# One block for all phases, earlier cross-attention loads and keys, and a reordered latent attention in an eight-phase transformer kernel

### What does this kernel compute?

```python
# x: (32, 64, 128); ctx: (32, 1601, 128); 16 heads of 8; every line adds to x
x = x + attention(norm(x), ctx[:, :64], causal)      # phase xattn0
x = x + state_space(layernorm(x))                    # phase ssm0
x = base + moe8(norm(attention over the batch axis)) # phases ffn0a, ffn0m
x = x + attention(layernorm(x), ctx)                 # phase xattn1, all 1601 keys
x = x + attention(layernorm(x), rope, alibi)         # phase attn1
x = base + moe4(norm(latent_attention(rmsnorm(x))))  # phases ffn1a, ffn1m

def latent_attention(x):                             # in ffn1a
    latent = layernorm(x @ Wdkv.T, ln_g, ln_b)       # 64 features
    k, v = latent @ Wuk.T, latent @ Wuv.T
    ...                                              # rope, causal softmax, @ Wo.T
```

### What was edited?

- All eight phases stand in one block. Cross attention takes a `Handoff` like the others; semaphores of phases that are over are cleared on GpSimd within a later phase (`retired`).
- Cross attention issues its weights and the context of the first two batches ahead of the last stores of the expert phase; the keys and values of batch 0 are projected ahead of the rows; the first spread query goes from GpSimd to VectorE; the row of ones in the key blocks is written once and copied by DMA instead of by two memsets.
- attn1 loads its weights once cross attention's last batch has begun its second pass of scores.
- The stage "latent" goes ahead of "scores", "norm_latent" and "turn_latent" come earlier; the latent rows' mean is taken out by centred weights, and the normalisation goes from VectorE to ScalarE.
- The state space phase stores its rows by position, and ffn0a loads whole tiles.
- The last chunk's stores of an expert phase are issued by the phase behind it.

The core of the diff, without the re-indentation, which makes most of its length:

```diff
 def attention_phase(...):
-        PIECES = P // B if by_position else 1
+        w_lat0 = sb("w_lat0", [P, 64]) if latent else None
+        lat_sum = sb("lat_sum", [P, 2]) if latent else None
-        xv = (tiles_by_position if by_position else tiles_by_batch)(x_in)
+        xv = tiles_by_batch(x_in)
...
             yield "turn", back, b + 1
             yield "bias", front, f
+            yield "latent", back, b + 1
             yield "scores", front, f
-            yield "latent", back, b + 1
             yield "stats", front, f + 1
+            yield "norm_latent", back, b + 1
             yield "turn_att", back, b
-            yield "norm_latent", back, b + 1
+            yield "turn_latent", back, b + 1
             yield "shift0", front, f
             yield "out", back, b
             yield "shift1", front, f
-            yield "turn_latent", back, b + 1
...
-                for q in range(PIECES):
-                    sp.dma_start(x_t[s][q * B:(q + 1) * B] if by_position else x_t[s][:],
-                                 xv[i * SLOTS + s, q] if by_position else xv[i * SLOTS + s]).then_inc(x_loaded[s], 16)
+                sp.dma_start(x_t[s][:], xv[i * SLOTS + s]).then_inc(x_loaded[s], 16)
...
             if before:
+                before.space_free(sp)
                 for dst, src in loads:
                     sp.dma_start(dst[:], src).then_inc(weights_loaded, 16)
...
+            def normalise_latent(i, g):
+                if latent:
+                    act.wait_ge(lat_rstd, i * GROUPS + g + 1)
...
+                    for s in slots_of(g):
+                        nc.scalar.activation(lat[s][:, 0:64], ps[s][:, 1, 3 * P:3 * P + 64], ACT.Identity,
+                                             scale=lat_r[g][:, s % GS:s % GS + 1]).then_inc(lat_ready, 1)
...
+            def center_weights(i, g):
+                if latent and i == 0 and g == 0:
+                    nc.vector.tensor_reduce(lat_sum[:, 0:1], w_lat[:], AX.X, ALU.add).then_inc(w_lat_steps, 1)
...
+                    nc.vector.tensor_tensor(w_lat0[:], w_lat[:], lat_sum[:, 1:2].broadcast_to([P, 64]),
+                                            ALU.subtract).then_inc(w_lat_steps, 1)

 def state_space_phase(...):
-        ov = out.rearrange("(i t p) d -> i p t d", t=TC, p=P)
+        ov = out.rearrange("(s i t b) d -> i b s t d", i=CH, t=TC, b=2)
...
             for c in range(CH):
                 sp.wait_ge(out_ready, c + 1)
-                sp.dma_start(ov[c], o[:, c].rearrange("p (t d) -> p t d", d=P)).then_inc(stored, 16)
+                for b in range(2):
+                    sp.dma_start(ov[c, b], o[b * S:(b + 1) * S, c].rearrange("p (t d) -> p t d", d=P)).then_inc(stored, 16)

 def cross_attention_phase(...):
+        def space_free(eng):
+            eng.wait_ge(second_in_psum, (B - 1) * NH + 1)
...
-                sp.dma_start(x_res[:, 0:TC], xv[0]).then_inc(x_loaded[0], 16)
+            for dst, src in first_loads:
+                sp.dma_start(dst[:], src).then_inc(kv_weights_loaded, 16)
+            sp.dma_start(c_t[0][:, 0:C_FIRST], ctx[:, 0, 0:C_FIRST]).then_inc(c_first_loaded, 16)
+            sp.dma_start(c_t[0][:, C_FIRST:KEYS], ctx[:, 0, C_FIRST:KEYS]).then_inc(c_loaded[0], 16)
                 for dst, src in loads:
                     sp.dma_start(dst[:], src).then_inc(q_weights_loaded, 16)
-                sp.dma_start(c_t[0][:], ctx[:, 0]).then_inc(c_loaded[0], 16)
-                for i in range(1, CH):
-                    sp.dma_start(x_res[:, i * TC:(i + 1) * TC], xv[i]).then_inc(x_loaded[i], 16)
-                sp.dma_start(c_t[1][:], ctx[:, 1]).then_inc(c_loaded[1], 16)
...
+            sp.dma_start(c_t[1][:], ctx[:, 1]).then_inc(c_loaded[1], 16)
+            before.finish_stores(sp)
+            for i in range(CH):
+                sp.dma_start(x_res[:, i * TC:(i + 1) * TC], xv[i]).then_inc(x_loaded[i], 16)
+            sp.wait_ge(zeroed, 4)
+            for par in range(2):
+                n = BLOCKS - 1 + par
+                sp.dma_start(k_block[par][MAX_ROW:KR, BLOCKS - n:BLOCKS].bitcast(F32),
+                             k_block[0][MAX_ROW:KR, 0:1].bitcast(F32).broadcast_to([PAIRS, n, KEYS])).then_inc(ones_loaded, 16)
...
-                nc.gpsimd.memset(k_block[0][MAX_ROW:KR].bitcast(F32), 1.0).then_inc(zeroed, 1)
+            nc.gpsimd.memset(k_block[0][MAX_ROW:KR, 0].bitcast(F32), 1.0).then_inc(zeroed, 1)
+            for c in range(NC):
+                keys_low(0, c)
+            for i in range(CH):
+                rstd_chunk(i)
...
+            dve.wait_ge(q_ready, 1)
+            nc.vector.tensor_tensor(q_bd_r[0][:].rearrange("p (h q) -> p h q", h=H), q_all[:, 0:S].unsqueeze(1).broadcast_to([P, H, S]),
+                                    head_mask[:].unsqueeze(2).broadcast_to([P, H, S]), ALU.mult).then_inc(q_first_spread, 1)
...
+            pe.wait_ge(kv_weights_loaded, 16 * len(first_loads))
+            pe.wait_ge(c_first_loaded, 16)
+            for c in range(NC):
+                keys_and_values(c)
+            before.psum_free(pe)
-                keys_and_values(0)
-                keys_and_values(1)
                 turn_rows(0)
-                keys_and_values(2)
                 queries(0)
                 for blk in range(BLOCKS):
                     query_copies(0, blk)
-                keys_and_values(3)

 def build(nc, dr, out):
-    end_phase(nc, sems)
-    cross_attention_phase(nc, dr, "xattn1", x_in=x3, out=x4)
-    sems = []
-    with nc.Block() as block:
+        x = cross_attention_phase(nc, block, f0.sems + e0.sems, "left", e0, dr, "xattn1", x_in=x3, out=x4)
```

More of the change, by code:

```diff
@@ L167, in attention_phase @@
         kept = sem("kept")
+        w_lat_steps = sem("w_lat_steps", latent)
         lat_in_psum = sem("lat_in_psum", latent)
@@ L832, in rows_stored, with move_chunk @@
             sp.wait_ge(stored, n // TC * 16 * STORES + 1)
+        def move_chunk(sp, i, ahead):
+            if ahead:
+                sp.wait_ge(hn_ready, i * TC + TC)
+                sp.sem_inc(wait_carried, 1)
+                sp.dma_start(xa[:], xv[i + 1]).then_inc(x_loaded, 16)
+            for t in range(TC):
+                sp.wait_ge(y_used, i * TC + t + 3)
+                if by_position:
+                    for q in range(P // B):
+                        sp.dma_start(ov[i * TC + t, q], y[q * B:(q + 1) * B, t]).then_inc(stored, 16)
+                else:
+                    sp.dma_start(ov[i * TC + t], y[:, t]).then_inc(stored, 16)
+            if ahead:
+                sp.dma_start(base[:], bv[i + 1]).then_inc(base_loaded, 16)
         def finish_stores(sp):
+            move_chunk(sp, CH - 1, ahead=False)
             rows_stored(sp, TILES)
@@ L855, in _ @@
             before.finish_stores(sp)
[L857 to L876, removed]
+            with sp.Fori(0, CH - 1) as i:
+                move_chunk(sp, i, ahead=True)
         @block.gpsimd
@@ L1609, in cross_attention_phase @@
         w_kv = sb("w_kv", [P, 2, P])
+        w_q = sb("w_q", [P, P])
+        w_q3 = sb("w_q3", [P, BLOCKS, MAX_ROW])
+        bq3 = sb("bq3", [MAX_ROW, BLOCKS])
+        c_t = [sb(f"c{n}", [P, KEYS]) for n in range(2)]
+        k_hi = sb("k_hi", [P, KEYS + 1], F32R)
+        k_lo = sb("k_lo", [P, KEYS], F32R)
+        k_full = sb("k_full", [P, 2, CK[-1][1]])
+        k_block0 = sb("k_block0", [KR, BLOCKS, KEYS], F32R)
+        q_copies = sb("q_copies", [MAX_ROW, BLOCKS, T])
+        q_all = sb("q_all", [P, T])
@@ L1622, in cross_attention_phase @@
-        k_block = [sb(f"k_block{n}", [KR, BLOCKS, KEYS], F32R) for n in range(2)]
-        v_t = [sb(f"v{n}", [P, NT, PAIRS, VW]) for n in range(2)]
+        head_mask = sb("head_mask", [P, H])
+        block_mask = sb("block_mask", [P, H // BLOCKS])
+        sel = sb("sel", [P, P])
+        pair_mask = sb("pair_mask", [PAIRS, PAIRS])
+        half = sb("half", [P, 2, TC])
+        ones = sb("ones", [1, P])
+        brow = sb("brow", [1, P])
+        w_ot = sb("w_ot", [P, P])
+        w_o = sb("w_o", [P, 2, 2, P])
@@ new lines, in cross_attention_phase @@
+        bv_wide = sb("bv_wide", [P, P])
+        bq_scaled = sb("bq_scaled", [P, 1])
+        bq3_scaled = sb("bq3_scaled", [MAX_ROW, BLOCKS])
+        k_block = [k_block0, sb("k_block1", [KR, BLOCKS, KEYS], F32R)]
+        v_t = [v0, sb("v1", [P, NT, PAIRS, VW])]
+        x_res = sb("x_res", [P, TILES, P])
+        o_bias = sb("o_bias", [P, P])
+        mom = sb("mom", [P, TILES, 6])
+        mv = sb("mv", [P, TILES, 2])
+        rstd = sb("rstd", [P, 2, TILES])
+        q_block = [sb(f"q_block{n}", [KR, BLOCKS * BC], F32R) for n in range(2)]
@@ L1624, in cross_attention_phase @@
+        q_top = sb("q_top", [MAX_ROW, BLOCKS, S], F32R)
+        q_rest = sb("q_rest", [MAX_ROW, BLOCKS, S])
+        part_max = sb("part_max", [P, PAIRS, NC])
+        neg_max = sb("neg_max", [P, PAIRS])
+        expo = [sb(f"expo{n}", [P, PAIRS * Q]) for n in range(EXPOS)]
+        o_sb = sb("o_sb", [P, 2 * Q])
+        r_sb = sb("r_sb", [P, 2 * Q])
```

(101 more changed lines are left out.)

976 lines of the change are left out of this document (437 added, 539 removed).

### Where does the old version spend its time?

One profiled execution on the slowest core, in us unless ns is written; L12 is line 12 of the kernel. 1 busy time (PEld: TensorE's weight loads), 2 busy tenths in 40 slices (PEclk: granted clock), 3 DMA queues, 4 the chain that ended last, 5 costly groups with the idle time before them and its releaser, 6 DMA issues. The chain is left out here.

```text
span 1714.0 us, 47478 instructions
## 1 busy us (share of the span) xinstructions
PE 1575.5 (92%) x16995; PEld 1262.4 (74%) x17010; DVE 1137.1 (66%) x2712; ACT 964.9 (56%) x1878; POOL 609.2 (36%) x613
## 2 busy tenths in 40 slices
PE   7989688995799999999999999999997898888998
PEld 5656465764388888888888888888885676666676
DVE  5665574654667778778787777777873675776444
ACT  4544354341476777777777777677775233444432
POOL 3431563121742434425334344353340433432000
PEclk9989898997899999999999999999999898998999
DMA  1120112013345455454455554544542001002000
GB/s 46 33 72 1 47 36 89 22 28 90 77 101 128 114 126 130 122 135 116 123 128 126 126 126 122 131 120 122 131 102 53 22 20 46 23 23 90 25 20 17
DMA packets 101946, 137.47 MB, mean 80 GB/s; under 512 B 27480, under 2 KB 71769, under 8 KB 101342
## 3 DMA queue, kind: packets, MB, share of 16 engines
q1 hardware_dynamic: 99546, 134.95, 31.1%
q10 hardware_dynamic: 2308, 1.27, 0.3%
HBM read 46.97 MB, written 10.49 MB: 34 GB/s over the span
## 5 line engine op out<-in xcount | busy, mean ns | idle before, releaser
L2042 DVE TENSOR_REDUCE xattn_part_max<-xattn_ring 128x1 f32<-128x400 f32 (+1 forms) x1024 | 518.4, 568 | 182.5 <-PE xattn_ring L2163 174.0
L1953 ACT ACTIVATE xattn_expo<-xattn_ps_b 128x512 f32<-128x512 f32 (+1 forms) x832 | 442.8, 603 | 107.6 <-PE xattn_ps_b L2186 104.2
L2186 PE MATMUL xattn_ps_b<-xattn_q_block,xattn_k_block 104*128 104x256 f32 (+1 forms) x1664 | 343.5, 301 | 4.1 <-DMA xattn_k_block<-xattn_k_lo 1.7
L2163 PE MATMUL xattn_ring<-xattn_k_hi,xattn_q_bd_r 128*128 128x400 f32 (+1 forms) x1024 | 321.8, 375 | 9.2 <-DVE xattn_part_max L2042 8.2
L2186 PEld LDWEIGHTS xattn_ps_b<-xattn_q_block,xattn_k_block 104*128 104x128 f32 (+1 forms) x1664 | 279.7, 186 | 44.0 <-issue 20.2
L1860 POOL TENSOR_TENSOR xattn_k_lo<-xattn_k_full,xattn_k_hi 128x400 fp32r<-128x400 f32 (+1 forms) x128 | 133.5, 1043 | 478.5 <-ACT xattn_k_full L1925 472.6
L2201 PE MATMUL xattn_ps_o<-xattn_expo,xattn_v 128*32 128x128 f32 x6656 | 208.3, 274 | 0.0
L2163 PEld LDWEIGHTS xattn_ring<-xattn_k_hi,xattn_q_bd_r 128*128 128x128 f32 x1024 | 171.7, 190 | 31.1 <-issue 15.9
L2201 PEld LDWEIGHTS xattn_ps_o<-xattn_expo,xattn_v 128*32 128x32 f32 x6656 | 173.9, 110 | 26.4 <-issue 21.8
L2151 PE MATMUL xattn_ring<-xattn_w_kv,xattn_c 128*128 128x128 f32 (+1 forms) x832 | 116.0, 279 | 0.0
L2151 PEld LDWEIGHTS xattn_ring<-xattn_w_kv,xattn_c 128*128 128x128 f32 (+1 forms) x832 | 107.2, 191 | 11.7 <-issue 2.2
(11 more groups left out here) (432 smaller groups left out, 2588.5 us busy)
## 6 DMA issues: line engine op xcount, KB each, us to landing
xattn_k_block<-xattn_k_hi SPq DMA_DIRECT2D x256, 100.1 KB, 2.2
xattn_c<-ctxT SPq DMA_DIRECT2D x32, 800.5 KB, 4.3
xattn_k_block<-xattn_k_hi SPq DMA_DIRECT2D x256, 100.0 KB, 2.2
xattn_k_block<-xattn_k_lo SPq DMA_DIRECT2D x128, 100.1 KB, 2.2
xattn_k_block<-xattn_k_lo SPq DMA_DIRECT2D x128, 100.0 KB, 2.2
ffn0m_w<-moe_w SPq DMA_DIRECT2D x2, 1024.0 KB, 6.9
ffn1m_w<-moe_w SPq DMA_DIRECT2D x2, 1024.0 KB, 6.2
xattn_x<-x SPq DMA_DIRECT2D x16, 64.0 KB, 2.0
```

Of the source, the lines that this page charges most:

```text
L1953: nc.scalar.activation(expo[n % EXPOS][0:kn, half * 512:half * 512 + 512], ps_b[0:kn, h % SCORES], ACT.Exp).then_inc(exp_ready, 1)
L2042: nc.vector.tensor_reduce(part_max[:, j, c:c + 1], src[:, 0:CK[c][1]], AX.X, ALU.max).then_inc(first_max, 1)
L2163: nc.tensor.matmul(dst[:, 0:w], q_bd_r[par][:, j * Q:(j + 1) * Q], k_hi[:, a:a + w], start=True, stop=True).then_inc(first_in_psum, 1)
L2186: m = nc.tensor.matmul(ps_b[0:kn, h % SCORES, blk % 2 * BC:(blk % 2 + 1) * BC], k_block[par][:, blk, k0:k0 + kn], q_block[par][:, blk * BC ...
```

### How fast was the old version?

| | before |
|---|---|
| median of 3 runs | 1713.0 us (1711.42 to 1715.71) |
| profiled execution, its own time | 1715.78 us |
| span of the profiled execution | 1714.0 us |
| TensorE (PE) busy | 1575.5 us, 92% |
| VectorE (DVE) busy | 1137.1 us, 66% |
| ScalarE (ACT) busy | 964.9 us, 56% |
| GpSimd (POOL) busy | 609.2 us, 36% |
| granted TensorE clock, mean | 0.96 of full speed |
| cross attention's part of the span | about 411 to 1324 us |

### What did the forecast say?

The prediction took a chain of short steps, with no engine full at most changed places, to set the time; savings of 14 + 4 + 8 + 12 + 2 = 40 us gave 1673 us, range 1658 to 1687 us.

### What happened to the run time?

Faster: a run takes 2.6% less time than it did.

The changed kernel takes 1669.2 us in the median of four runs (1665.58 to 1672.07), the kernel before 1712.3 us (four runs, 1711.42 to 1715.71). The ratio is 0.9744, with a 95% interval of 0.972 to 0.9767: 43.1 us less. The profiled execution took 1669.47 us, against 1715.78 us before, which is 3.5 us above the median of the kernel before.

A forecast was written before the change was run, and what follows sets the result against it.

The forecast's parts named there:

- Entry of cross attention: From the expert phase's last addition to the first score matmul: 29.2 us falls to about 15 us, 14 us saved.
- turning, query projection and spread: Work remaining between the rows' normalisation and the first score matmul at cross attention's entry: about 4.5 us.
- stores and row load: The expert phase's last stores and the row load, remaining ahead of cross attention's first scores: about 6.5 us.
- statistics and normalisation: Row work remaining after the row load, ahead of cross attention's first scores: about 4 us.
- First batch's maxima: Cross attention's first batch: some 4 us more saved, as VectorE's 5.79 us normalisation runs beside a GpSimd memset cut to a quarter.
- Exit of cross attention: After cross attention, 12.6 us falls to about 5 us with the next weights and rows there early: 8 us saved.
- Latent phase: Latent attention: stages put ahead of the scores run beside the maxima; 1.9 us for each of six half rounds, 12 with start.
- Position-wise load: First pair of tiles: one transfer per tile instead of four of 0.42 us, less a later store: 2 us saved.
- Cross attention's loop: The long loop of 32 batches, untouched in its order; no saving counted in the sum.
- The rival, a loop 45 us slower by moved buffers: Cross attention's loop loses about 1.4 us a batch through moved buffers or stores, giving 1718 us; chance of slower 0.02.

### Why was the prediction right in the sum and wrong in one mechanism?

The forecast was 1673 us (1658 to 1687), 40 us faster than 1713.0; it came to 1669.2 us, 43.1 us faster. The main causes of the measured outcome are two. Cross attention's context, weights and first keys no longer stand between the expert phase and the first scores: with the loads put back behind the expert phase's last stores, the way from the start of its last additions to the first score matmul went from 19.7 to 33.8 us (31.8 before) and the kernel to 1682.1 us. And the latent attention phase, from its first row statistics to its last output addition, is 14.5 us shorter, mostly because its latent rows are ready beside the maxima (some 5 us of it, by an estimate below, are TensorE's clock): the stages were moved ahead of the scores, and their normalisation from VectorE to ScalarE, and with either of these put back the whole of the gain was lost (133.9 or 146.6 us for the phase, against 117.9 after and 132.4 before). That the sum came out about 3 us off is in part luck: terms missed by +3.6, -1.9 and -2 us, the latent term was reached with the help of a clock that had not been forecast, and 2.5 us more came in the loop, where no change was forecast.

Point by point:

- **Entry of cross attention, forecast 14 us, measured 12.1.** The mechanism, loads and first keys taken out of the line between the expert phase and the first scores, was right. The step that was mis-sized is "turning, query projection and spread (about 4.5)": from the end of the first normalisation to the first score it took 7.7 us. Eight matmuls of query copies (5.16 us) stand ahead of the scores in TensorE's order, and the granted clock was 0.68 of full speed from 404 to 420 us; what each of the two costs was not measured alone. Ahead of that, stores and row load took 5.7 us (forecast 6.5), statistics and normalisation 3.7 (forecast 4).
- **First batch's maxima, forecast 4 us, measured 7.6.** The forecast was that VectorE's normalisation would be quicker with less GpSimd memset beside it. Putting the two memsets of the rows of ones back cost 6.1 us, so it had the right cause and counted too little. It priced the one normalisation that had run beside a memset (5.79 us). That one stayed slow (4.91 us, beside other GpSimd work); the one that became fast was the next (5.24 us before, 1.11 after), because GpSimd's list now ends before it. The two together went from 11.0 to 6.0 us. The other 2.6 us come behind the second one: there the granted clock was 0.61 from 453.3 to 462.0 in the kernel before, after its scores had waited 4.5 us for VectorE, and 1.00 from 433.0 to 448.5 in the changed kernel.
- **Exit of cross attention, from its last addition to the next phase's first projection, forecast 8 us, measured 7.8.** The mechanism, weights and rows there early, was right: with the next phase's weights, and its first rows behind them, loaded only after the last addition, 6.0 us came back in a kernel that still had one block.
- **Latent phase, forecast 12 us, measured 14.5. Here a step of the argument failed.** The prediction said of the stages of the latent rows: "Put ahead of the scores, these run beside the maxima", that is, by their order alone. With the new order and the normalisation on VectorE the phase took 133.9 us, no less than before: VectorE is the engine that does the maxima, so nothing that it must do can run beside them. With the normalisation on ScalarE and the old order it took 146.6 us, 14.2 more than before, as two exponentials waited behind the normalisation and stood ahead of copying its result; a lower clock (0.87, 0.91 before) is part of that. Of these three arrangements only both together gain. The prediction never spoke of the move to ScalarE, and reached its size by taking 1.9 us off the gap of 3.04 us between the end of the maxima and the next projection; the gap after is 1.2 us. The other part of the difference is TensorE's clock. In the kernel before, three half rounds of this phase took 14.7 to 14.8 us and three 16.3 to 16.5 us, the longer ones with projection steps of 0.43 us in place of 0.22 us; after, those between 1437 and 1504 us take 13.4 us each, with the short steps. The mean granted clock of the phase went from 0.91 to 0.95. An estimate from these rows: about 1.6 us in each of three halves, 5 us of the 14.5, is clock. Without it the gain would be about 9.5 us, less than the 12 us forecast, so that the term was met and passed is luck.
- **Position-wise load, forecast 2 us, measured none that lasts.** Loading whole tiles should have brought the first rows of ffn0a 2 us sooner. They were normalised at 183.2 us in the changed kernel's trace, and at 183.4 to 184.6 us in the six others with the same code up to here, against 185.6 us before. But the phase's first output addition came at 206.3 us in the kernel before, at 204.4 us in the changed kernel's trace, and at 206.2 to 207.6 us in the six others. From 200 to 206 us the changed kernel's trace has this line (length of the stretch, busy us of each engine, granted clock, DMA share, GB/s):

```profile
200.00:206.00 6.00, 4.13 (x53) 2.96 (x54) 5.14 (x17) 2.70 (x7) 2.01 (x4) 1.00 0.01 3
```

and that of the kernel with the late weights behind cross attention, the same code up to here, has:

```profile
200.00:206.00 6.00, 4.48 (x43) 2.64 (x44) 4.48 (x13) 1.99 (x5) 1.13 (x1) 0.55 0.00 0
```

TensorE's clock was at full speed (2.4 GHz) in the one and mostly at the half (0.55 on average) in the other, and the second fell from 0.4 us behind the first to 1.9 us by the first output addition. In the other five the clock was 0.54 to 0.67 there, in the kernel before 0.84. What made it fall in six and not in the one is open.
- **Cross attention's loop, forecast no change, measured 2.5 us less.** It took 819.9 us from the first to the last negated maxima, and 818.9 to 820.4 in the six other traces with the change, against 822.4 before. The kernel before has only one trace, of an execution 3.5 us above its median, so whether the 2.5 us are the change's stays open; they do not come from the row of ones, as the run with the memsets back has 818.9.
- **The rival, a loop 45 us slower by moved buffers,** didn't occur.
- **The last expert phase** took 1.7 us more than before in the changed kernel's trace, and 0.0 to 1.3 us more in the others. The cause is open.

These times were read from single profiled executions, whose spans differ by 46.3 us. Of this, 3.2 us lie ahead of the first expert phase's last additions and are of one execution: the changed kernel's trace has them at 400.7 us, but six others with the same code up to there (but for the late loads of one) have 403.7 to 405.3 us, and the kernel before has 403.9. The rest is 43.1 us, as between the medians.

### What carries over to other kernels?

Work runs beside an engine's long instruction only if none of its steps is on that engine, and none of its later steps stands behind something long on another: moving a stage earlier and moving it to another engine are one change, and here the first alone gained nothing and the second alone cost 14 us. The same holds for prefetch: the order "keys first" was worth 3.8 us with the context already loaded, and with the loads late it held ready rows back by 13.7 us (16.2 us from statistics to normalisation in place of 2.6). Where a chain of short steps crosses two phases, list what its first instruction on each engine waits for, and look for the weights before blaming the barrier: late weights, with the rows' load behind them, cost 6.0 us of the 7.8 us here; the end of the block delayed the first of them by 3.1 us, and part of that was hidden.

### What did the runs show of the hardware?

A normalisation tile of 0.31 us on VectorE took 4.87 us beside GpSimd work, an elementwise multiplication and a memset; four such tiles took 1.1 us in a gap of GpSimd's list and 4.3 to 7.1 us beside its long instructions. The matmuls behind such a wait were slow too: with the granted clock at 0.60 in place of 1.00, the rest of the first batch's maxima took 18.0 in place of 15.5 us. And a head start of 2.4 us over the kernel before was mostly kept in one execution, with a granted clock of 1.00 from 200 to 206 us, and lost in six with the same code, at 0.54 to 0.67.
